# Attention scores from two float32r parts per number, on four 32-row tiles of TensorE, with full-array mask products

**Trace summary.** One profiled execution on the slowest core, in us unless ns is written; L12 is line 12 of the kernel. 1 busy time (PEld: TensorE's weight loads), 2 busy tenths in 40 slices (PEclk: granted clock), 3 DMA queues, 4 the chain that ended last, 5 costly groups with the idle time before them and its releaser, 6 DMA issues.

```text
span 943.4 us, 21591 instructions
## 1 busy us (share of the span) xinstructions
PE 836.2 (89%) x7232; PEld 347.5 (37%) x7232; DVE 667.3 (71%) x1024; ACT 600.0 (64%) x1290; POOL 277.2 (29%) x371
## 2 busy tenths in 40 slices
PE   2588899999999999899898988979999999999875
PEld 1221223323233332223244444534545454545333
DVE  4688888888888898878875665647676767666313
ACT  1157777787777788768785655646566656565531
POOL 2321231544446345162352515301111111111100
PEclk9579999999999999999998997979999999999797
DMA  5824141335444244423215142241211111111010
GB/s 134 217 51 109 45 101 41 70 75 118 98 98 107 56 98 104 93 52 75 70 39 119 39 95 52 56 102 42 55 55 52 52 52 52 52 52 38 19 31 12
DMA packets 66590, 67.81 MB, mean 72 GB/s; under 512 B 17377, under 2 KB 49121, under 8 KB 66529
## 3 DMA queue, kind: packets, MB, share of 16 engines
q1 hardware_dynamic: 66528, 67.02, 29.7%
HBM read 33.69 MB, written 27.79 MB: 65 GB/s over the span
## 4 chain that ended last, share of the span: by engine, by line
PE 72%; issue 8%; ACT 7%; DVE 5%; SPq 4%; DMA 2%; POOL 1%; ACTq 0%; DVEq 0%; POOLq 0%
PE ps_o L578 20%; PE ps_t L559 15%; PE ps_step L479 9%; PE ps_s L540 7%; PE ps_step L486 5%; ACT probs L704 4%; PE ps_step L451 3%; DVE shift_words L851 3%; PE ps_s L546 2%; PE ps_t L564 2%; PE ps_step L446 2%; PE ps_step L473 2%; SPq L381 2%; PE ps_step L457 2%; SPq L360 1%
## 5 line engine op out<-in xcount | busy, mean ns | idle before, releaser
L851 DVE TENSOR_REDUCE shift_words<-ps_s 128x2 f32<-128x1024 f32 (+3 forms) x512 | 513.2, 1021 | 137.1 <-PE ps_s L546 94.3
L704 ACT ACTIVATE probs<-ps_t 128x512 f32<-128x512 f32 (+3 forms) x1024 | 484.8, 520 | 183.5 <-PE ps_t L564 104.0
L559 PE MATMUL ps_t<-qr,kr 51*128 51x512 bf16 (+3 forms) x1024 | 278.1, 353 | 47.3 <-ACT probs L704 36.0
L540 PE MATMUL ps_s<-kr,qr 48*128 48x512 bf16 (+3 forms) x1024 | 251.2, 354 | 14.8 <-DVE shift_words L851 11.4
L578 PE MATMUL ps_o<-probs,vaug 128*32 128x512 f32 (+3 forms) x2048 | 239.6, 541 | 0.5 <-ACT probs L704 0.5
L559 PEld LDWEIGHTS ps_t<-qr,kr 51*128 51x128 bf16 x1024 | 72.6, 93 | 302.7 <-ACT probs L704 247.0
L1022 POOL TENSOR_TENSOR shift_words<-shift_words 128x16 f32<-128x16 f32 x64 | 13.9, 217 | 281.5 <-DVE shift_words L851 281.5
L564 PE MATMUL ps_t<-halves_b 64*128 64x64 bf16 (+1 forms) x1024 | 87.1, 207 | 0.0
L546 PE MATMUL ps_s<-halves_b 64*128 64x128 bf16 (+1 forms) x1024 | 83.6, 206 | 0.0
L564 PEld LDWEIGHTS ps_t<-halves_b 64*128 64x128 bf16 x1024 | 66.6, 98 | 17.0 <-issue 3.9
L540 PEld LDWEIGHTS ps_s<-kr,qr 48*128 48x128 bf16 x1024 | 59.7, 94 | 26.5 <-DVE shift_words L851 20.7
(11 more groups left out here) (107 smaller groups left out, 697.0 us busy)
## 6 DMA issues: line engine op xcount, KB each, us to landing
parts_a<-qk_parts_A SPq DMA_DIRECT2D x56, 128.0 KB, 2.5
parts_b<-qk_parts_B SPq DMA_DIRECT2D x56, 128.0 KB, 2.5
qr<-parts_a SPq DMA_DIRECT2D x64, 96.0 KB, 2.7
kr<-parts_a SPq DMA_DIRECT2D x64, 96.0 KB, 2.7
qr<-parts_b SPq DMA_DIRECT2D x64, 96.0 KB, 2.5
kr<-parts_b SPq DMA_DIRECT2D x64, 96.0 KB, 2.5
o_cols<-o_raw SPq DMA_DIRECT2D x256, 16.0 KB
recip_cols<-recip SPq DMA_DIRECT2D x16, 256.0 KB, 3.6
```

Of the source, the lines that this page charges most:

```text
L540: mm = nc.tensor.matmul(bank[:, r, 0:keys], qr[part, g, pair, 128 * qt:128 * qt + 128], kr[part, g, pair, 0:keys], start=True, stop=layer ...
L559: mm = nc.tensor.matmul(bank[:, q0:T], kr[part, g, pair, 128 * kb:128 * kb + 128], qr[part, g, pair, q0:T], start=True, stop=layer == LA)
L704: nc.scalar.activation(probs[:, kb % 2, j, q0:T], ps_t[j % 2][:, q0:T], ACT.Exp, scale=1.0 if layer == LA else float(DH) ** -0.5).then_inc ...
L851: nc.vector.tensor_reduce(shift_words[:, g % 2, first:first + stride + 1:stride], ps_s[pair][:, :, 0:keys], AX.X, ALU.max, negate=True).th ...
```

**Old kernel.**

| what | before |
|---|---|
| median of 3 runs | 944.27 us |
| the profiled execution, its own time | 945.45 us |
| its span in the profile | 943.4 us |
| TensorE (PE) busy | 836.2 us, 89% |
| VectorE (DVE) busy | 667.3 us, 71% |
| ScalarE (ACT) busy | 600.0 us, 64% |
| GpSimd (POOL) busy | 277.2 us, 29% |
| chain that ended last: PE / ACT / DVE | 72% / 7% / 5% |
| DMA moved | 67.81 MB |

**Task.**

```python
def attn_a(x, w1, b1, w2, b2):
    q, k, v = split_heads(x @ w1 + b1)            # 16 heads, 8 features each
    a = softmax(q @ k.T) @ v                      # no scale, no mask
    return a @ w2 + b2
def attn_b(x, wq, wk, wv, wo):
    q, k, v = rope(heads(x @ wq.T)), rope(heads(x @ wk.T)), heads(x @ wv.T)
    s = where(causal_mask, -inf, (q @ k.T) / sqrt(8))
    return (softmax(s) @ v) @ wo.T
def ffn(x):                                       # int weights / 127
    return (silu(x @ wg.T) * (x @ wu.T)) @ wd.T
x = x + attn_a(layernorm(x)); x = x + ffn(layernorm(x))
x = x + attn_b(layernorm(x)); x = x + ffn(layernorm(x))
```

**Modification.** Each query and key number is split into two float32r parts instead of three bf16 parts, and a score is the sum of three products of parts instead of six. With two more slots for the maxima (ones on the key side) a head takes 32 contraction rows, so that the four heads of a group lie in four 32-row tiles of `qr` and `kr`. The two `ps_t` heads and the two `ps_s` heads of a half-quad are different ones. In layer B the mask products follow all four and use all 128 rows. The middle part and its cast on ScalarE go away; the parts are stored in HBM as float32, with the fixed rows of zeros and ones among them; the maxima are split into two float32r parts, turned by a float32r product with an identity.

```diff
-PARTS = 3
+PARTS = 2
-PRODUCTS = 6
-Q_PARTS = (0, 0, 0, 1, 1, 2)
-K_PARTS = ((0, 3), (3, 2), (5, 1))
-SIDE = 64
+Q_STORES = ((0, 0, 1), (1, 0, 2))
+K_STORES = ((0, 0, 2), (2, 0, 1))
+FIXED = 3
+SIDE = 32
-        parts_dram = [... (NB, 2, PRODUCTS, 2, HALF, H, T), BF16).ap() for n in "ab"]
+        parts_dram = [... (NB, 2, H, HALF, FIXED + 1, 2, T), F32).ap() for n in "ab"]
-        qr = sb("qr", [128, G, PAIRS, T], BF16)
-        kr = sb("kr", [128, G, PAIRS, T], BF16)
+        qr = sb("qr", [128, G, T])
+        kr = sb("kr", [128, G, T])
-        ROWS_DMAS, O_DMAS, PARTS_DMAS, SHIFT_DMAS = 4, J, 9, 2
+        ROWS_DMAS, O_DMAS, PARTS_DMAS, SHIFT_DMAS = 2, J, 6, 2
...
-            def scores(layer, g, i, pair, number_of_group, job):
+            def scores(layer, g, i, half, number_of_group, job):
-                for r in (1, 0):
-                    part = slice(SIDE * r, SIDE * r + PROD)
-                    mm = nc.tensor.matmul(bank[:, r, 0:keys], qr[part, g, pair, 128 * qt:128 * qt + 128],
-                                          kr[part, g, pair, 0:keys], start=True, stop=layer == LA)
-                if layer == LB:
-                    for half, first in ((0, 0), (1, 64)):
-                        for r in range(2):
-                            part = slice(SIDE * r, SIDE * r + 64)
-                            mm = nc.tensor.matmul(bank[:, r, keys - 128 + first:keys], halves_b[part, EYE, half, :],
-                                                  halves_b[part, MASK_S, half, first:128],
-                                                  start=False, stop=half == 1)
+                for r in range(PAIRS):
+                    j = PAIRS * (1 - half) + r
+                    part = slice(SIDE * j, SIDE * (j + 1))
+                    mm = nc.tensor.matmul(ps_s[half][:, r, 0:keys], qr[part, g, 128 * qt:128 * qt + 128].bitcast(F32R),
+                                          kr[part, g, 0:keys].bitcast(F32R), start=True, stop=layer == LA)
+            def mask_scores(i, half):
+                for r in range(PAIRS):
+                    mm = nc.tensor.matmul(ps_s[half][:, r, keys - 128:keys], identb[:, :], masks_b[:, MASK_S, :],
+                                          start=False, stop=True)
                 mm.then_inc(s_ready, 1)
...
+                part = slice(SIDE * j, SIDE * (j + 1))
+                mm = nc.tensor.matmul(ps_t[j % 2][:, q0:T], kr[part, g, 128 * kb:128 * kb + 128].bitcast(F32R),
+                                      qr[part, g, q0:T].bitcast(F32R), start=True, stop=layer == LA)
+            def mask_scores_t(kb, j):
+                nc.tensor.matmul(ps_t[j % 2][:, q0:q0 + 128], identb[:, :], masks_b[:, MASK_T, :],
+                                 start=False, stop=True).then_inc(st_ready, 1)
...
-                scores_t(turn.layer, g, kb, PAIRS * pair, unit)
-                if turn.layer == LB:
-                    scores_t(turn.layer, g, kb, PAIRS * pair + 1, unit + 1)
-                if group:
-                    scores(group[0], group[2], kb, pair, G * turn.job + g + 2, turn.job + (g >= 2))
-                if turn.layer == LA:
-                    scores_t(turn.layer, g, kb, PAIRS * pair + 1, unit + 1)
+                scores_t(turn.layer, g, kb, j, unit)
+                if group:
+                    scores(group[0], group[2], kb, half, G * turn.job + g + 2, turn.job + (g >= 2))
+                scores_t(turn.layer, g, kb, j + 1, unit + 1)
+                if turn.layer == LB:
+                    mask_scores_t(kb, j)
+                    mask_scores_t(kb, j + 1)
+                if group and group[0] == LB:
+                    mask_scores(kb, half)
...
-            def mid_part(kind, b, odd=None):
...
-                nc.scalar.copy(qk_parts[kind][:, 1, :, :], qk_rest[kind][:, :, :]).then_inc(mid_done[kind], 1)
...
-            def low_part(kind, b):
...
-                nc.gpsimd.tensor_tensor(qk_parts[kind][:, 2, :, :], qk_rest[kind][:, :, :], qk_parts[kind][:, 1, :, :],
-                                        ALU.subtract).then_inc(low_done[kind], 1)
```

More of the change, by code:

```diff
@@ L28 @@
 I32 = mybir.dt.int32
+F32R = mybir.dt.float32r
 ACT = mybir.ActivationFunctionType
@@ L40 @@
 WSCALE = 1.0 / 127.0
-PARTS = 3
+PARTS = 2
 HALF = DH // 2
-PRODUCTS = 6
-Q_PARTS = (0, 0, 0, 1, 1, 2)
-K_PARTS = ((0, 3), (3, 2), (5, 1))
-PROD = PRODUCTS * DH
-SIDE = 64
-KROWS = PROD + PARTS
+Q_STORES = ((0, 0, 1), (1, 0, 2))
+K_STORES = ((0, 0, 2), (2, 0, 1))
+FIXED = 3
+SIDE = 32
+SHIFT_ROW = 2 * FIXED
 PAIRS = J // 2
-HEADS = [PAIRS * (j % 2) + j // 2 for j in range(J)]
 BIG = -3.0e38
@@ L142 @@
 HIGH_B_QUAD = 11
-REST_DMAS = 15
-CASTS = 5
-TWO_ONES = float(np.array([0x3F803F80], np.uint32).view(np.float32)[0])
+REST_DMAS = 11
+CASTS = 6
 LOOP_A = (2, 6)
@@ L177, in sem @@
             return ctx.enter_context(nc.semaphore(name))
-        parts_dram = [nc.dram_tensor(f"parts_{n}", (NB, 2, PRODUCTS, 2, HALF, H, T), BF16).ap() for n in "ab"]
+        parts_dram = [nc.dram_tensor(f"parts_{n}", (NB, 2, H, HALF, FIXED + 1, 2, T), F32).ap() for n in "ab"]
         recip_dram = nc.dram_tensor("recip", (H, T), F32).ap()
@@ L186, in hybrid_block_kernel @@
         v_all = sb("v_all", [128, NB, TT, D])
-        qr = sb("qr", [128, G, PAIRS, T], BF16)
-        kr = sb("kr", [128, G, PAIRS, T], BF16)
+        qr = sb("qr", [128, G, T])
+        kr = sb("kr", [128, G, T])
         vaug = sb("vaug", [128, G, TT, J, OROW])
         probs = sb("probs", [128, 2, J, T])
[L191 to L202, removed]
+        maxes = sb("maxes", [128, 2, J * TT])
+        shift_words = sb("shift_words", [128, 2, PARTS * J * TT], F32R)
+        shift_rows = sb("shift_rows", [PARTS * J * TT, 128])
+        fixed_rows = sb("fixed_rows", [128, 2 * T])
         o_raw = sb("o_raw", [128, 2, T])
@@ L216, in hybrid_block_kernel @@
         normed_t = {k: sb(f"normed_t_{k}", [128, T]) for k in kinds}
-        qk_parts = {k: sb(f"qk_parts_{k}", [128, PARTS, 2, T], BF16) for k in "AB"}
-        qk_rest = {k: sb(f"qk_rest_{k}", [128, 2, T]) for k in "AB"}
+        qk_parts = {k: sb(f"qk_parts_{k}", [128, PARTS, 2, T], F32R) for k in "AB"}
         qk_raw = sb("qk_raw", [128, 2, T])
@@ L235, in hybrid_block_kernel @@
         identf = sb("identf", [128, 128])
-        halves_f = sb("halves_f", [128, 3, 2, 128])
         identb = sb("identb", [128, 128], BF16)
-        halves_b = sb("halves_b", [128, 3, 2, 128], BF16)
-        MASK_S, MASK_T, EYE = range(3)
+        identr = sb("identr", [128, 128], F32R)
+        masks_f = sb("masks_f", [128, 2, 128])
+        masks_b = sb("masks_b", [128, 2, 128], BF16)
+        MASK_S, MASK_T = range(2)
         cosines = sb("cosines", [128, T])
@@ L289, in hybrid_block_kernel @@
         high_done = {k: sem(f"high_done_{k}") for k in "AB"}
-        mid_done = {k: sem(f"mid_done_{k}") for k in "AB"}
-        rest_done = sem("rest_done_B")
-        low_done = {k: sem(f"low_done_{k}") for k in "AB"}
+        low_done = sem("low_done_B")
         rope_mul, rope_done = sem("rope_mul"), sem("rope_done")
@@ L328, in _ @@
                     (cosines[:, :], rope_cos), (sines[:, :], rope_sin)]
-            for side in (0, SIDE):
-                for kind, src in ((MASK_S, mask_s), (MASK_T, mask_t), (EYE, ident)):
-                    rest.append((halves_f[side:side + 64, kind, :, :], src.rearrange("(f p) c -> p f c", f=2)))
+            rest += [(masks_f[:, MASK_S, :], mask_s), (masks_f[:, MASK_T, :], mask_t)]
             assert len(rest) == REST_DMAS
@@ L335, in _, with store_parts @@
                 sp.dma_start(dst, src).then_inc(loaded["rest"], 16)
-            def store_parts(layer, b):
+            def store_parts(layer, b, reads=0):
                 kind = "AB"[layer]
[L340 to L346, removed]
+                if layer == LA:
+                    sp.wait_ge(step_read, reads)
+                else:
+                    sp.wait_ge(low_done, b + 1)
+                parts = qk_parts[kind][:, :, :, :].bitcast(F32)
+                for side, stores in ((0, Q_STORES), (1, K_STORES)):
+                    rows = parts_dram[layer][b, side].rearrange("h i n e t -> i h (n e t)")
+                    own = slice(64 * side, 64 * side + 64)
+                    for n, part, count in stores:
+                        src = parts[own, part:part + count, :, :].rearrange("p s e t -> p (s e t)")
+                        sp.dma_start(rows[:, :, 2 * T * n:2 * T * (n + count)], src).then_inc(parts_stored[layer], 16)
+                    sp.dma_start(rows[:, :, 2 * T * FIXED:], fixed_rows[own, :]).then_inc(parts_stored[layer], 16)
             def load_rows(group, number):
@@ L354, in load_rows @@
                     sp.wait_ge(parts_stored[layer], 16 * PARTS_DMAS * (b + 1))
-                for r in range(2):
-                    heads = slice(J * g + PAIRS * r, J * g + PAIRS * (r + 1))
-                    part = slice(SIDE * r, SIDE * r + PROD)
-                    for tile, side in ((qr, 0), (kr, 1)):
```

(84 more changed lines are left out.)

69 lines of the change are left out of this document (23 added, 46 removed).

**Forecast.** The prediction took TensorE to bound both layers, busy 95.56 of 100 us in A and 94.66 in B. From 944 us it took 30 for layer A and 7 for layer B, giving 907 us, range 870 to 965.

**Outcome.** Change in run time: +31.4%.

The changed kernel takes 1245.08 us (median of four runs, 1238.72 to 1245.86) against 945.66 us (the median of before with a fourth run), 1.314 times as long (95% interval 1.307 to 1.321). The profiled execution took 1245.86 us, its span is 1243.8 us.

The account below looks back on a forecast made before the run.

Parts of the forecast that it names:

- the larger DMA traffic lies off the path: Whole kernel: the larger DMA traffic, 0.38 of the queues' share in layer A, was claimed not to affect the time.
- float32r streams as bf16 does: Score products, the open term: if at bf16's rate, one round of some 0.2 us goes from each layer A half-quad.
- the strongest way to slower: float32r streams like float32: layer A half-quads go from 0.63 to about 1.0 us, total about 1070 us; slower overall 0.21.
- the weight loads: Layer A half-quads: four weight loads in a row take back part of the 0.2 us round, leaving 0.15 us saved.
- The gain in layer A: 0.15 us in 256 half-quads is 38 us; VectorE's share and waits for two buffers keep about a quarter, leaving 30 us.
- an average of 85.66%: VectorE's busy time in a layer A stretch, 85.66 of 100 us, read as letting A give back at most about 14%.
- the forecast of 5 to 10 us saved: Layer B: one product round goes, less serial full-array masks and two tiling changes; 0.02 to 0.04 us saved per half-quad.

**Why the prediction was wrong.**

The prediction said 907 us, 4% faster; the kernel takes 1245.08 us, 300 us over the 945 before.

**The main cause is the stores of the parts, which the prediction dismissed in half a sentence** ("the larger DMA traffic lies off the path"). The new layout in HBM makes 4 the outermost dimension of each store where it was 64. The trace after shows a DMA share of 0.25 while they run, as 4 of 16 engines give, at 99 GB/s; before it was 0.87 and 177 GB/s. A job's 2 MB then take about 21 us, and the maxima and softmax sums that the same queue issues behind them come late: TensorE waited 65.8 us in all for the maxima (9.7 before) and VectorE 109.4 us for the sums (6.2 before). With each store cut into four of 16 rows, and the same bytes and products, the share rose to 0.89 and the kernel took 1078.84 us. So the narrow stores alone cost at least 166 of the 300 us. The failed step is that I counted bytes and the average share of the queues, and did not look at the shape of the stores or at who stands behind them in the queue. A page bears this out: the Trainium skill, "DMA: Bandwidth & Descriptors", section "Rules for kernel authors", says that an outermost dimension smaller than 16 confines a DMA to at most that many engines. The traces agree, with a share of 0.25 at an outermost dimension of 4 and 0.89 at 16.

**That float32r streams as bf16 does was right for the columns, but not for the round.** Four products of 512 columns on four tiles start together and take 0.50 us each, so the strongest way to slower, a float32-like rate with half-quads of 1.0 us, did not happen. The time ended on the slower side for other reasons. But where every round was made twice, the second started 0.34 us behind the first at 512 columns and 0.22 us at 256, against 0.22 and 0.12 us between a bf16 round and the next on its tiles before. Some 0.1 us is added to each round. The prediction took something off for the weight loads; these take 0.18 us each now and 0.09 before, but that they are the 0.1 us is not shown.

**The gain in layer A was mis-sized; nothing of it arrived.** The forecast was 0.15 us saved in each half-quad, from 0.63 us, and 30 us in all. The 0.63 us came from one half-quad whose second product started late. Between 150 and 490 us the median from the first of the four products to whatever follows them was 0.54 us before and 0.55 with the stores repaired. When nothing holds them up the four went from 0.53 to 0.43 us, so 0.1 us was there to save. But with one round the second transposed product now waits for the buffer that an exponential frees, as in a half-quad of 0.66 us where it started 0.23 us late (before the change that product stood in the second round anyway). In the feed-forward stretch of a job five quads took 16.34 us with the stores repaired and 16.05 before. VectorE was busy for 14.78 and 14.70 us of these, 92%, where the prediction had read an average of 85.66%, and ScalarE for 13.43 and 13.97, so a shorter TensorE list has little to give there. Whether VectorE or the exponentials set this pace is not shown; no run took work off either. The whole job of layer A still took 60.45 us at full clock, 57.18 before, and VectorE's wait for the sums in it was 3.95 us, 0.38 before; these sums were issued right behind 24 stores, so even repaired the stores delay what stands behind them.

**In layer B the forecast of 5 to 10 us saved became about 82 us lost** (with the stores repaired, over its eight jobs). The prediction named the four full-array masks and the changes of tiling but let the round that is saved pay for them, with 0.02 to 0.04 us left over per half-quad. Measured at full clock, with no wait, a half-quad grew from 0.72 to 0.77 us at 512 columns and from 0.50 to 0.64 at 256. The mask work is the larger part of the 82 us: with the stores repaired and the masks left out, the kernel took 1018.33 us, 60 us less. How much of that the masks cost in the kernel before, no run measured. Put alone into the kernel before, between its products, full-array masks made it 1.182 times as long, 17 us more per job at a clock of 0.95, because products of different tilings hardly overlap: a half-quad of 256 columns went from 0.50 to 1.18 us. The Trainium skill, "TensorEngine Tiling (Array Packing)", section "Key Properties", says that a change of tiling mode drains TensorE; the starts 0.16 to 0.22 us apart, each within 0.07 us of the recorded end of the product ahead, agree, though these rows cannot tell a drain from products that wait for the same rows of the array. The changed kernel has fewer such changes, and half-array masks in the same place made it no faster (1.178 times the time of before, against 1.140), so the form of the masks alone is not shown to be its cost. At full clock one group takes 12.44 us (1042.05 to 1054.49) against 10.82 before (724.96 to 735.78), and TensorE is idle in it for 1.65 us against 0.92, as the exponentials start later. By this one group a job loses an estimated 1.62 x 4 = 6.5 us of the 13.5 us that a job without stores lost. The rest, some 7 us, goes with the clock, 0.83 in these jobs and 1.00 before.

**What stays open** is what lowers the clock. It was 0.70 to 0.89 in jobs without masks, lower with half-array masks than with full ones, 0.52 with a mask behind the first product although TensorE was busy throughout, and between 0.84 and 0.97 with every score product of layer B made twice. No run isolates it, and so the share of float32r, of the masks and of the clock in layer B's 82 us is not settled. Also open is the 52 us that the start and layer A keep with the stores repaired; some 17 us of it fall before the first reciprocal. The repair's own price is likely a part, as SyncE then issues 24 stores in 12 to 13 us where the kernel before issued 9 in 7.8 us. No run separates these.

**What to carry to other kernels.**

When a layout changes, read each DMA's outermost dimension and ask which small transfers wait behind it in the same queue; a DMA share that stands at a quarter while the queue is full shows narrow transfers, not too many bytes. Before counting on a shorter TensorE list, read in the stretch that repeats how loaded the next engines are and which buffer each product waits for, not an average over the layer, and measure the piece to be saved in many places, not in one row. Products of another tiling in the middle of a packed round cost a serial turn each; put them where nothing could have overlapped.

**What the runs showed of the hardware.**

- A float32r product of 32 rows and 512 columns is one instruction of 0.50 us, four at once on four tiles; the bf16 product of 51 rows took 0.39, and a float32 product of 512 columns 1.13 us in two instructions. The weights of a float32r product load in 0.18 us at full clock, those of the bf16 product in 0.09. A second float32r round on the same tiles started 0.34 us behind the first at 512 columns and 0.22 us at 256.
- Stores with 4 rows outermost held the DMA share at 0.25, and with 16 at 0.89. With 4 rows their backlog lengthened the issue of small unrelated DMAs on the same queue: four moves of 16 KB took 7.29 us to issue instead of 2.71.
- In the run with each half-quad's first mask right behind its product, TensorE's granted clock was at its lower level (1.2 GHz) nearly throughout (0.52) in jobs of 95 us in which TensorE was busy all the time, after a stretch at 2.4 GHz with the same program and a busy time of 34.99 in 35 us.
